# Expert outputs added to token rows in DRAM by accumulating indirect transfers, instead of gathered back by attention

## The diff under test

The router now stores `xs`, with the shared expert's part, to a DRAM array `x`, one sequence at a time. Each expert's weighted rows are added to `x` by indirect transfers that accumulate, one expert after the other, with the tokens' numbers as addresses; `yo` has two buffers of a whole expert. Empty slots point to spare rows behind the tokens'. Attention loads `x` into `xs` by plain transfers on ScalarE's queue: four of a tile, and one of the other twelve tiles. The array of slot outputs, the table of slots of each token, and the zero fill of its slots past 512 (64 blocks of 256 KB) go; two fills of 768 rows come.

```diff
 mamba, sync:
-            eng.dma_start(dr["ye"][SLOTS:, :]..., io["zeros"]).then_inc(cleared, 16)
-            for c in range(COMMON, CAP // P):
-                eng.dma_start(dr["ye"][0:SLOTS, :]...[c], spread(io["zeros"], [EXPERTS, P * D])).then_inc(cleared, 16)
+            for n in ("xn", "x"):
+                eng.dma_start(dr[n][TOKENS:, :].rearrange("(c p) d -> c (p d)", p=P), spread(io["zeros"], [CAP // P, P * D]))\
+                   .then_inc(cleared, 16)
 router, sync:
             with eng.Fori(0, SEQS) as b:
                 eng.wait_ge(xn_ready, b * TPS + TPS)
-                eng.dma_start(dr["xn"].rearrange("(b t p) d -> b p t d", p=P, t=TPS)[b], xn[:, :, :])\
+                eng.dma_start(dr["xn"][0:TOKENS, :].rearrange("(b t p) d -> b p t d", p=P, t=TPS)[b], xn[:, :, :])\
                    .then_inc(xn_stored, 16)
+                eng.wait_ge(x_stored, b * 16)
+                eng.wait_ge(x_upd, b * TPS + TPS)
+                eng.dma_start(dr["x"][0:TOKENS, :].rearrange("(b t p) d -> b p t d", p=P, t=TPS)[b],
+                              xs[:, bass.ds(b * TPS, TPS), :]).then_inc(x_stored, 16)
             eng.wait_ge(xn_stored, 16 * SEQS)
+            eng.wait_ge(x_stored, 16 * SEQS)
 experts, gpsimd:
+            def add_rows(q, i, chain):
+                for c in range(count):
+                    eng.wait_ge(y_ready, i * TR + q * count + c + 1)
+                    if c == 0:
+                        after(eng, y_added[1 - q], (i + q) * (16 * count))
+                        after(eng, y_added[q], i * (16 * count))
+                    chain.done(eng.tensor_tensor(idxa[:, q, c:c + 1], idxs[:, c:c + 1], zi[:, 0:1], ALU.add))
+                    eng.indirect_dma_start(dr["x"], bass.IndirectOffsetOnAxis(ap=idxa[:, q, c:c + 1], axis=0),
+                                           yo[:, q, c, :], None, compute_op=ALU.add).then_inc(y_added[q], 16)
             def one_round(i):
                 for q in range(2):
...
+                    if not begin:
+                        chain.done(eng.tensor_tensor(idxs[:, :], idxp[:, q, :], zi[:, 0:count], ALU.add))
                     chain.done(eng.tensor_tensor(idxp[:, q, :], idx[:, q, :, 0], zi[:, 0:count], ALU.add))
                     for c in range(count):
                         eng.indirect_dma_start(xg[:, q, c, :], None, dr["xn"], ...).then_inc(xg_ld[q], 16)
+                    if not begin:
+                        add_rows(q, i - 1, chain)
 experts, scalar:
-                after(eng, y_stored[n % 2], (t - n % 2) * 8)
-                eng.activation(yo[:, n % 2, :], ps[:, 6 + n % 2, :], ACT.Copy, scale=...).then_inc(y_ready, 1)
-            def store(t, e, n):
-                eng.wait_ge(y_ready, t + 1)
-                eng.dma_start(dr["ye"]...[e * CT + (first + n % count)], yo[:, n % 2, :]).then_inc(y_stored[n % 2], 16)
+                    after(eng, y_added[n // count % 2], i * (16 * count))
+                q, c = n // count % 2, n % count
+                eng.activation(yo[:, q, c, :], ps[:, 6 + n % 2, :], ACT.Copy, scale=ws[:, q, c:c + 1]).then_inc(y_ready, 1)
 attention, gpsimd:
-            def add_row(b, t, k):
-                after(eng, y_added[t], (b * TOP_K + k) * 16)
-                eng.indirect_dma_start(xs[:, b * TPS + t, :], None, dr["ye"],
-                                       bass.IndirectOffsetOnAxis(ap=gsp[:, b * TPS + t, k:k + 1], axis=0),
-                                       compute_op=ALU.add).then_inc(y_added[t], 16)
-            for k in range(TOP_K):
-                for t in range(TPS):
-                    add_row(0, t, k)
 attention, scalar:
+            x = dr["x"][0:TOKENS, :].rearrange("(t p) d -> p t d", p=P)
+            for t in range(TPS):
+                eng.dma_start(xs[:, t, :], x[:, t, :]).then_inc(x0_ld[t], 16)
+            eng.dma_start(xs[:, TPS:, :], x[:, TPS:, :]).then_inc(x_ld, 16)
 attention, vector:
-                eng.wait_ge(y_added[t], (b + 1) * (16 * TOP_K))
+                if isinstance(b, int) and b == 0:
+                    eng.wait_ge(x0_ld[t], 16)
+                else:
+                    eng.wait_ge(x_ld, 16)
```

More of the change, by code:

```diff
@@ L25 @@
 TILES = SEQS * TPS
+TOKENS = SEQS * SEQ
 KD = D // P
@@ L201, in _ @@
             eng.dma_start(dr["slots"][0:SLOTS, :].rearrange("(e n) o -> e (n o)", e=EXPERTS),
-                          spread(io["zeros"].bitcast(U32)[0:1, 0:2 * CAP], [EXPERTS, 2 * CAP])).then_inc(cleared, 16)
-            eng.dma_start(dr["ye"][SLOTS:, :].rearrange("(o p) d -> o (p d)", o=1), io["zeros"]).then_inc(cleared, 16)
-            for c in range(COMMON, CAP // P):
-                eng.dma_start(dr["ye"][0:SLOTS, :].rearrange("(e c p) d -> c e (p d)", c=CAP // P, p=P)[c],
-                              spread(io["zeros"], [EXPERTS, P * D])).then_inc(cleared, 16)
+                          spread(io["empty"], [EXPERTS, 2 * CAP])).then_inc(cleared, 16)
+            for n in ("xn", "x"):
+                eng.dma_start(dr[n][TOKENS:, :].rearrange("(c p) d -> c (p d)", p=P), spread(io["zeros"], [CAP // P, P * D]))\
+                   .then_inc(cleared, 16)
             eng.wait_ge(tbl_ld, 16)
-            eng.wait_ge(cleared, 16 * (CAP // P - COMMON + 2))
+            eng.wait_ge(cleared, 3 * 16)
         @block.gpsimd
@@ L588, in mamba, with router @@
         clear_semaphores(nc, sems)
-def router(nc, io, xs, cst, tbl, zi, gslot, most, scattered, dr):
+def router(nc, io, xs, cst, tbl, zi, most, scattered, dr):
     with ExitStack() as ctx:
@@ L644, in router @@
         w_ld, prep, wr_hi, wr_lo = sem("w_ld"), sem("prep"), sem("wr_hi"), sem("wr_lo")
-        step, pstep = sem("step"), sem("pstep")
+        step, pstep, x_stored = sem("step"), sem("pstep"), sem("x_stored")
         ln_var, ln_sd, xn_ready, xn_stored = sem("ln_var"), sem("ln_sd"), sem("xn_ready"), sem("xn_stored")
@@ L671, in _ @@
             whole = FS // P
-            eng.wait_ge(prep, 4)
+            eng.wait_ge(prep, 3)
             eng.dma_start(raw[2][:, 0:whole, :], io["ws_down"][0:whole * P, :].rearrange("(k p) n -> p k n", p=P))\
@@ L749, in _ @@
             eng.memset(C[:, :, :], 0.0).then_inc(prep, 1)
-            eng.memset(gslot[:, TILES:, :], 0).then_inc(prep, 1)
             eng.tensor_copy(tokf[:, :], tok0).then_inc(prep, 1)
-            eng.wait_ge(prep, 4)
+            eng.wait_ge(prep, 3)
             def norm(b, chain):
@@ L845, in place @@
                 chain.done(eng.tensor_tensor(scf[:, :], scf[:, :], dump, ALU.add))
-                eng.tensor_scalar(gslot[:, bass.ds(b * TPS, TPS), :], scf[:, :].rearrange("p (t k) -> p t k", k=TOP_K),
-                                  float(SLOTS), None, ALU.min)
                 eng.tensor_copy(scu[:, :], scf[:, :]).then_inc(slots_ready, 1)
@@ L1003, in experts @@
         idxp = sb("idxp", [P, 2, count], U32)
+        idxs = sb("idxs", [P, count], U32)
+        idxa = sb("idxa", [P, 2, count], U32)
         xg = sb("xg", [P, 2, count, D])
@@ L1010, in experts @@
         h_lo = sb("h_lo", [P, MF * P], F32R)
-        yo = sb("yo", [P, 2, D])
+        yo = sb("yo", [P, 2, count, D])
         a_raw = sb("a_raw", [P, ATT]) if also else None
@@ L1026, in experts @@
         y_ps, y_ready = sem("y_ps"), sem("y_ready")
-        y_stored = [sem(f"y_stored{i}") for i in range(2)]
+        y_added = [sem(f"y_added{i}") for i in range(2)]
         a_ld, a_hi_ready, a_lo_ready, a_stored = sem("a_ld"), sem("a_hi_ready"), sem("a_lo_ready"), sem("a_stored")
@@ L1110, in _ @@
         def _(eng):
+            def add_rows(q, i, chain):
[7 more added lines that the diff above has]
+                                           yo[:, q, c, :], None, compute_op=ALU.add).then_inc(y_added[q], 16)
             def one_round(i):
                 chain = Steps(eng, pstep)
+                begin = isinstance(i, int) and i == 0
                 for q in range(2):
@@ L1133, in _ @@
                     one_round(i)
+                chain = Steps(eng, pstep)
+                for q in range(2):
+                    chain.done(eng.tensor_tensor(idxs[:, :], idxp[:, q, :], zi[:, 0:count], ALU.add))
+                    add_rows(q, ROUNDS - 1, chain)
+                for q in range(2):
+                    eng.wait_ge(y_added[q], ROUNDS * (16 * count))
         @block.scalar
@@ L1147, in x_high, with output @@
                 eng.activation(x_hi[:, n % 2, :], ps[:, 0, :], ACT.Copy).then_inc(x_hi_ready, 1)
-            def output(t, e, n):
+            def output(t, i, e, n):
                 eng.wait_ge(y_ps, t + 1)
@@ L1152, in output @@
                     eng.wait_ge(ws_ready, e + 1)
-                after(eng, y_stored[n % 2], (t - n % 2) * 8)
-                eng.activation(yo[:, n % 2, :], ps[:, 6 + n % 2, :], ACT.Copy,
-                               scale=ws[:, n // count % 2, n % count:n % count + 1]).then_inc(y_ready, 1)
-            def store(t, e, n):
-                eng.wait_ge(y_ready, t + 1)
```

(43 more changed lines are left out.)

## The program it belongs to

```python
x = L0_attn_u
x = x + L0_attn(layernorm(x))                 # state-space mixer
x = x + L0_ffn(layernorm(x))                  # mixture of experts
x = x + L1_attn(layernorm(x))                 # causal attention, 16 query heads, 4 key heads
x = x + L1_ffn(layernorm(x))                  # low-rank experts

# L0_ffn: 32 experts, top 6, F = 352, capacity C = 768 rows of each expert
scores = softmax(x2d @ wg_router.T);  topk_w, topk_idx = top_k(scores, 6)
topk_w = topk_w / (sum(topk_w) + 1e-20)
xe[expert, position] = x2d[token]             # position by order of arrival, if < C
ye = (silu(xe @ w_gate) * (xe @ w_up)) @ w_down
y  = sum over k of topk_w[:, k] * ye[expert_k, position_k]
out = y + silu(x2d @ ws_gate) * (x2d @ ws_up) @ ws_down
```

## Where the time went without the edit

| | us |
|---|---|
| time, median of 3 runs | 3092.76 (3089.21 to 3092.86) |
| profiled execution: its own time / its span | 3098.13 / 3096.3 |
| PE busy | 2819.5 (91%) |
| DVE, ACT, POOL busy | 1586.1, 1179.0, 715.0 |
| PE busy between 1300 and 1700 us (experts) | 400.00 of 400.00 |
| PE busy between 1700 and 2050 us (experts, start of attention) | 282.82 of 350.00 |
| PE busy between 2300 and 2600 us, with gathers for later sequences | 292.27 of 300.00 |
| PE busy between 2600 and 2900 us, without | 289.20 of 300.00 |
| mean granted TensorE clock | 0.947 |

### Profiler output for the unedited kernel

The page is one execution under the profiler, slowest core; times in us unless marked ns, Lnnn a source line. Parts: engine busy times, 40 slices in busy tenths (PEclk is TensorE's granted clock), DMA queues, the critical chain, the costliest instruction groups (busy, mean ns, idle before and its releaser), DMA issues. The chain is left out here.

```text
span 3096.3 us, 40580 instructions
## 1 busy us (share of the span) xinstructions
PE 2819.5 (91%) x14290; PEld 2195.3 (71%) x14290; DVE 1586.1 (51%) x2962; ACT 1179.0 (38%) x2353; POOL 715.0 (23%) x687
## 2 busy tenths in 40 slices
PE   6889988899799889999999999379999999999798
PEld 3655646556577689999999999257777777777554
DVE  5555656556544244444444444046666656666432
ACT  3323223232222144444444444045555555555311
POOL 0422314224143321111111111344133133111000
PEclk8989989899799999999999999689999999999899
DMA  9000000000200065655556564566355255230000
GB/s 348 31 1 1 1 0 0 0 1 1 85 14 14 18 221 187 207 190 196 200 178 200 189 203 165 150 155 150 109 136 151 69 149 139 96 109 28 28 27 27
DMA packets 182608, 322.95 MB, mean 104 GB/s; under 512 B 33248, under 2 KB 83168, under 8 KB 182208
## 3 DMA queue, kind: packets, MB, share of 16 engines
q1 hardware_dynamic: 136912, 228.89, 22.2%
q0 software_dynamic: 27136, 58.84, 8.3%
q10 hardware_dynamic: 18432, 33.56, 2.8%
HBM read 258.23 MB, written 80.25 MB: 109 GB/s over the span
## 5 line engine op out<-in xcount | busy, mean ns | idle before, releaser
L1277 PE MATMUL e_ps<-e_w_hi,e_x_hi 128*128 128x352 f32 x1024 | 354.5, 346 | 0.0
L1279 PE MATMUL e_ps<-e_w_hi,e_x_lo 128*128 128x352 f32 x1024 | 332.6, 325 | 0.0
L1278 PE MATMUL e_ps<-e_w_lo,e_x_hi 128*128 128x352 f32 x1024 | 330.6, 323 | 0.0
L1608 ACT ACTIVATE t_pr<-t_ps,t_nb,t_rs 128x128 f32<-128x128 f32 (+3 forms) x256 | 156.8, 616 | 262.6 <-DVE t_nb L1718 262.5
L1147 ACT ACTIVATE e_x_hi<-e_ps 128x512 fp32r<-128x512 f32 x128 | 76.4, 597 | 321.6 <-PE e_ps L1270 321.6
L1278 PEld LDWEIGHTS e_ps<-e_w_lo,e_x_hi 128*128 128x128 f32 x1024 | 193.7, 189 | 0.0
L1277 PEld LDWEIGHTS e_ps<-e_w_hi,e_x_hi 128*128 128x128 f32 x1024 | 193.6, 189 | 0.0
L1279 PEld LDWEIGHTS e_ps<-e_w_hi,e_x_lo 128*128 128x128 f32 x1024 | 192.1, 188 | 0.0
L1852 PE MATMUL t_ps<-t_w_hi,t_x_hi 128*128 128x512 f32 (+1 forms) x512 | 181.4, 354 | 6.9 <-ACT t_qr L1573 5.3
L1912 PE MATMUL t_ps<-t_kT,t_qT 128*128 128x512 f32 (+3 forms) x512 | 177.3, 445 | 2.8 <-issue 2.8
L501 PE MATMUL a_ps<-a_xnT,a_w_in 128*128 128x512 f32 x384 | 175.1, 620 | 0.0
(11 more groups left out here) (300 smaller groups left out, 6630.0 us busy)
## 6 DMA issues: line engine op xcount, KB each, us to landing
expert_rows<-e_yo ACTq DMA_DIRECT2D x128, 256.0 KB, 3.9
t_w_hi<-att_hi SPq DMA_DIRECT2D x32, 1024.0 KB, 5.4
t_w_lo<-att_lo SPq DMA_DIRECT2D x32, 1024.0 KB, 7.8
e_raw_g<-in_w_gate SPq DMA_DIRECT2D x32, 704.0 KB, 4.4
e_raw_u<-in_w_up SPq DMA_DIRECT2D x32, 704.0 KB, 4.3
e_raw_d<-in_w_down SPq DMA_DIRECT2D x32, 512.0 KB, 4.0
e_a_raw<-in_w_att SPq DMA_DIRECT2D x16, 640.0 KB, 9.2
att_hi<-e_a_hi SPq DMA_DIRECT2D x16, 640.0 KB, 6.6
```

The lines of the kernel that those rows point to most:

```text
L1277: eng.matmul(out, hi, w_hi[w][:, q, k, :], start=(k == 0), stop=False)
L1278: eng.matmul(out, hi, w_lo[w][:, q, k, :], start=False, stop=False)
L1279: mm = eng.matmul(out, lo, w_hi[w][:, q, k, :], start=False, stop=(k == ks - 1))
L1608: ins = eng.activation(pr[:, (g * NU + u) % PRS, k * w:(k + 1) * w], ps[:, (g * NU + u) % 2, k * w:(k + 1) * w], ACT.Exp, bias=nb[:, c:c + 1],
```

## Timing with the edit

Change in run time: -1.4%.

| | before | after |
|---|---|---|
| time, median of 4 runs, us | 3090.99 (3088.04 to 3092.86) | 3048.19 (3046.72 to 3050.83) |
| ratio, 95% interval | | 0.9863 (0.9846 to 0.988) |
| profiled execution: span | 3096.3 | 3044.8 |
| router's last update to the experts' first product | 1072.2 to 1094.0: 21.8 | 1065.0 to 1090.8: 25.8 |
| experts' first product to the last scaled tile | 1094.0 to 1963.6: 869.6 | 1090.8 to 1953.6: 862.8 |

The change saves 42.8 us, 1.4%. First the end of the experts in the timeline of the changed kernel (start us, us, engine, line, operation, in brackets the engine's idle time before and what released it); it answers to the earlier trace rows. The last line is attention's first turn: TensorE turns (transposes) the normalized rows for its products.

What follows compares the result with a forecast made beforehand. The prediction took TensorE to bound the expert stage, with a hole of 61.9 us behind it. Its terms, -42.6 + 7 + 3 = -33 us, gave 3060 us, 8 in 10 between 3043 and 3080.

Steps and rivals of the forecast that it cites:

- The main cause: Before attention's first turn: 24 accumulating gathers of the first sequence, chained on GpSimd, fill 50 us of TensorE's 61.9 us without work.
- the other 72 gathers: In attention, the later sequences' gathers lie beside a busy TensorE, so removing them was counted as nothing.
- The step that adds beside the experts would hide: Experts: the other adds cost GpSimd 8.4 us of an expert's 27.2, run an expert behind, and should hide.
- The way to slower: Experts: adds into DRAM take the queue 8 us per 128 rows, 32 an expert; about 3214 us; slower 0.09.
- Loads for gathers: Attention's start: plain loads replace the first 24 gathers; 53.6 us to the first turn become 11, saving 42.6.
- The end of the experts: At the experts' end an accumulating scatter, 1.57 us of GpSimd then a landing, replaces a plain store: about 3 us added.
- The router's store: After the router's last update a store of one megabyte must land before the experts begin: 7 us added.

## Looking back

### Why the prediction was right, and where its terms were not

The forecast was faster, 3060 us with a range of 3043 to 3080; the time was 3048.19.

The main cause is the one that it named. Attention's first layer norm stood behind 24 accumulating gathers that GpSimd issued in a chain, and TensorE had nothing to do for 61.9 us. With these gathers alone taken out of the old kernel that hole fell to 11.4 us and the time by 53.3, to 3038.5. The change replaces them by plain loads and a longer end of the experts, which give 11.7 us back: the hole is 23.0 us, 38.9 less than before. That the other 72 gathers, beside a busy TensorE, were worth nothing held too: from the first turn to its end attention took 889.3 us with them and 889.9 without.

The step that adds beside the experts would hide was right. One takes GpSimd 1.57 us and lands (from issue to the rows being in place) in 6.0 us (median; 10.8 at most), and TensorE stayed busy 700.0 of 700 us. The way to slower, 8 us of the queue for each add and so 32 for an expert, did not happen: the experts' stage got shorter, at 27 us an expert, and adds overlapped. One went out 2.1 us after another (1407.62 and 1409.74) that landed only 10.5 us after its issue.

Three terms of the sum were mis-sized.

- Loads for gathers: 53.6 us from attention's start to its first turn were to become 11, and became 7.2 (1969.4 to 1976.6), a gain of 46.5 and not 42.6. I took a landing of 7 us from the weights' 7.8; the loads of `x` landed in 2.9 to 6.8 us, and the first tile's statistics began 2.9 us after attention did.
- The end of the experts: an accumulating scatter in place of the last plain store was to cost 3 us. From the last scaled tile to attention's start it was 8.2 us before (1963.65 to 1971.89) and 15.8 after, 7.6 more. Of these the scatter's issue and landing explain 3 to 4, by whether the landing counts from the start or the end of the issue: it was issued 1.2 us after the tile's scaling began, took 1.55 us to issue and landed in 4.7, where the last store was issued after 0.7 us, in 0.34, and landed in 2.1. The other 3 to 5 us lie between the landing and attention's start. GpSimd, which used to be done long before, now waits for the last add and only then goes past the second experts stage, which is skipped, to the barrier. That is argued from the order of the program and was not tried.
- The router's store: 7 us were forecast for a megabyte that must land before the experts begin; the stretch from the router's last update to their first product grew by 4.0 (21.8 to 25.8). All of it went when a store of the same size, put ahead of that update, took the last one's place (21.4). The four stores landed in 4.3 to 4.5 us, the last one alone on the queues, not in the 7.8 of a weight load among others. The Trainium skill, in "DMA: Bandwidth & Descriptors" under the anatomy of one DMA, fits 2.0 us plus the bytes over 436 GB/s for a transfer from GpSimd's queue; the estimate by it is 4.4 us for one megabyte, and the trace agrees, with 4.4 us on SyncE's queue.

One term was missing: the experts' stage itself, for which the sum had no change, became 6.8 us shorter (869.6 to 862.8). Most of that is where the tiles start: the tables that the change removed and added moved them in SBUF. With nothing but unused bytes that put the operands of the old kernel's expert products at the same places within 512 bytes, its stage became 5.5 us shorter (864.1). It ran 4174 matmuls in 700 us instead of 4146, the changed one 4175, and its time fell by 6.8 us (3089.23 to 3082.42; the interval allows 4 to 10). In that steady stretch the adds and the removed stores have no part: with the stores put back beside the adds the count stayed at 4175. At the stage's end the removed stores have a small one: with them back the changed kernel's stage took 864.4 us, 1.6 more.

Together, -38.9 + 4.0 - 6.8 = -41.7 us, against -42.8 measured. The remaining 1.1 us are within the interval; the zero fill that the change took away at the start may hold them, though the time stayed at 3048.00 us with it put back. The forecast came out 12 us too slow, 6.8 of them the missing term and 3.0 the router's store. That the loads and the experts' end, wrong by 3.9 and 4.6 us in opposite directions, did not show in it is luck.

### What to carry to other kernels

A chain of small transfers at the head of a stage was paid in full (50.5 us), while accumulating transfers spread over a stage bound by TensorE cost nothing (4175 matmuls in 700 us with them, 4174 without). Move them to where their data is made, and count what the move puts at the two stage ends: here 11.7 us between experts and attention and 4.0 at the router's end. A landing time read among other transfers (7.8 us for a megabyte) was a poor price for one that ran alone (4.4). When a change adds or removes SBUF tiles, compare the count of matmuls in a stretch where TensorE is always busy before giving a shift of under 1% to the change itself.

### What the runs showed of the hardware

TensorE's pace at an unchanged granted clock of 1.00 depended on where the tiles start in SBUF: 4146 and 4144 matmuls in 700 us with the weight tiles 416 and 448 bytes past a multiple of 512 (the turned rows 64 and 96), 4174 and 4175 with 0 (the turned rows 224). Over all eight kernels it is 4141 to 4146 in the three with the former places and 4172 to 4175 in the five with the latter. Which operand does it, and by what step, was not separated; a shift by 32 bytes was not enough. The Trainium skill, in "SBUF — State Buffer" under operand start alignment, asks for a multiple of the element size, 4 bytes here; all of these places keep that rule, and the trace shows a different speed among them.

Indirect transfers that accumulate into DRAM cost GpSimd the same as those that accumulate into SBUF, 1.575 and 1.570 us for 128 rows of 2 KB. In place of the plain stores they raised the DMA share of the experts' stage from 0.58 to 0.76, and with plain stores beside them to 0.85, without slowing TensorE in 700 us of it.
